# Five of seven low-part subtractions of the preparation go from VectorE to GpSimd, around its gathers of edge rows

## The edit

Groups 0 to 4 are subtracted on GpSimd: 0, 1 and 2 ahead of its gathers of window rows, 3 and 4 between these and its gathers of window edges. VectorE keeps groups 5 and 6, with a semaphore of their own. `take_high` is not changed: for group g it waits until the low part of group g - 2 is done (`s_low`), as before.

```diff
+        s_lowdve = sem("h_low_part_ready_by_vector")
...
+            LOW_BY_POOL = 5
...
-                        sp.wait_ge(s_low, g + 1)
+                        if g < LOW_BY_POOL:
+                            sp.wait_ge(s_low, g + 1)
+                        else:
+                            sp.wait_ge(s_lowdve, g + 1 - LOW_BY_POOL)
...
+                    def low_part(g):
+                        a, b = xrange(g)
+                        pool.wait_ge(s_high, g + 1)
+                        nc.gpsimd.tensor_tensor(out=zp[:, a:b, D:2 * D], in0=rows_of(g)[:, 0:b - a, :],
+                                                in1=high[g % 2][:, 0:b - a, :], op=ALU.subtract).then_inc(s_low, 1)
+
+                    for g in range(3):
+                        low_part(g)
                     pool.wait_ge(s_row, 1)
                     gather_windows(pool, win_rows, dst, start_i, s_rowld)
+                    for g in range(3, LOW_BY_POOL):
+                        low_part(g)
                     pool.wait_ge(s_first, 1)
                     gather_windows(pool, win_src, src, first_i, s_winld)
                     gather_windows(pool, win_dst, dst, first_i, s_winld)
...
                         nc.vector.tensor_tensor(zp[:, a:b, D:2 * D], rows_of(g)[:, 0:b - a, :], high[g % 2][:, 0:b - a, :],
-                                                ALU.subtract).then_inc(s_low, 1)
+                                                ALU.subtract).then_inc(s_lowdve, 1)
...
                         row_norms(g)
-                        if g:
+                        if g > LOW_BY_POOL:
                             low_part(g - 1)
```

## The computation

```python
h = jnp.maximum(_layernorm(x, axis=-1), 0.0)          # h = relu((x - m) / sqrt(v + eps))
z = h
for l in range(2):
    weights = jax.nn.softmax(z @ envW[l] + envb[l], axis=-1)          # 4 experts
    agg = segment_sum(z[src], dst, N) / maximum(count, 1)
    combined = jnp.concatenate([agg, z], axis=-1)
    outputs = jnp.einsum('nd,kdo->nko', combined, W[l]) + z[:, None, :]
    z = relu(jnp.einsum('nk,nko->no', weights, outputs))
return x + z
```

## Where the time went without the edit

| what | before |
|---|---|
| median time, us | 1668.42 |
| time of the profiled execution, us | 1671.23 |
| its span, us | 1669.4 |
| PE busy, whole span | 1537.7 us (92%) |
| DVE busy, whole span | 882.3 us (53%) |
| ACT busy, whole span | 568.9 us (34%) |
| POOL busy, whole span | 1225.4 us (73%) |
| low part on DVE (L460), 7 of them | 14.1 us, 2019 ns each |
| last of the edge windows on DVE (L499, L500) | 69.96 to 70.73 us |
| first gather of layer one on POOL (L722) | 73.34 us |
| first matmul of TensorE in the layers (L1425) | 86.82 us |

### Profiler output for the unedited kernel

One profiled execution on the slowest core, in us unless ns is written; L12 is line 12 of the kernel. 1 busy time (PEld: TensorE's weight loads), 2 busy tenths in 40 slices (PEclk: granted clock), 3 DMA queues, 4 the chain that ended last, 5 costly groups with the idle time before them and its releaser, 6 DMA issues. The chain is left out here.

```text
span 1669.4 us, 35038 instructions
## 1 busy us (share of the span) xinstructions
PE 1537.7 (92%) x8488; PEld 1107.7 (66%) x8489; DVE 882.3 (53%) x2026; ACT 568.9 (34%) x1246; POOL 1225.4 (73%) x1186
## 2 busy tenths in 40 slices
PE   1179999999999999999985699999999999999998
PEld 1056677776667777666763477777777777777775
DVE  7846666666676566667653144444444334444444
ACT  5334444444443444444330122222222222222221
POOL 2477777777777777777773777777777777777775
PEclk9999999999999999999998699999999999999999
DMA  9867677677767777777779987777777777787776
GB/s 284 316 209 214 201 224 219 211 220 226 218 201 219 215 215 219 225 218 208 212 256 350 322 248 243 238 240 243 238 234 240 228 234 237 239 239 239 245 241 193
DMA packets 157766, 393.09 MB, mean 235 GB/s; under 512 B 36717, under 2 KB 60808, under 8 KB 157732
## 3 DMA queue, kind: packets, MB, share of 16 engines
q0 software_dynamic: 92544, 302.70, 60.9%
q10 hardware_dynamic: 33576, 62.88, 10.4%
q1 hardware_dynamic: 31612, 27.07, 5.3%
HBM read 347.20 MB, written 45.37 MB: 235 GB/s over the span
## 5 line engine op out<-in xcount | busy, mean ns | idle before, releaser
L722 POOL DMA_INDIRECT ring<-zp_dram,gather_idx x1152 | 1204.9, 1046 | 391.1 <-issue 270.1
L1490 PE MATMUL agg_ps<-zp,stage 128*128 128x258 f32 x1568 | 456.1, 327 | 6.9 <-PEq L102 6.9
L1522 PE MATMUL mix_ps<-w_sb,turned_z 128*128 128x512 f32 x784 | 400.7, 611 | 9.3 <-PEq L102 9.2
L1522 PE MATMUL mix_ps<-w_sb,turned_m 128*128 128x512 f32 x784 | 389.3, 596 | 8.3 <-PEq L102 8.3
L1492 PE MATMUL agg_ps<-zp,stage 128*128 128x256 f32 x1568 | 387.7, 283 | 0.0
L1161 ACT ACTIVATE stage<-counts_sb 128x512 fp32r<-128x512 uint8 (+1 forms) x416 | 248.4, 605 | 397.5 <-ACTq L102 396.5
L1451 PE MATMUL agg_ps<-ring,onehot 128*128 x1248 | 377.5, 334 | 6.2 <-PEq L102 5.9
L1490 PEld LDWEIGHTS agg_ps<-zp,stage 128*128 128x128 f32 x1568 | 298.4, 190 | 63.2 <-issue 59.5
L1492 PEld LDWEIGHTS agg_ps<-zp,stage 128*128 128x128 f32 x1568 | 298.7, 190 | 37.9 <-issue 37.9
L1456 PE MATMUL agg_ps<-ring,onehot 128*128 x1248 | 316.1, 283 | 0.0
L1451 PEld LDWEIGHTS agg_ps<-ring,onehot 128*128 128x128 f32 x1248 | 237.3, 190 | 43.4 <-issue 42.0
(11 more groups left out here) (155 smaller groups left out, 884.1 us busy)
## 6 DMA issues: line engine op xcount, KB each, us to landing
ring<-zp_dram,gather_idx POOLq DMA_INDIRECT x1152, 3.8
zp_dram<-zp SPq DMA_DIRECT2D x7, 1792.0 KB, 7.8
a_dram<-counts_sb ACTq DMA_DIRECT2D x16, 784.0 KB, 5.0
zp_dram<-parts ACTq DMA_DIRECT2D x49, 256.0 KB, 2.7
counts_sb<-a_dram ACTq DMA_DIRECT2D x16, 784.0 KB, 7.5
zp<-zp_dram ACTq DMA_DIRECT2D x4, 1792.0 KB, 23.4
parts<-in_x ACTq DMA_DIRECT2D x48, 128.0 KB
out_x<-z_out ACTq DMA_DIRECT2D x48, 128.0 KB
```

The lines of the kernel that those rows point to most:

```text
L722: pool.indirect_dma_start(out=ring[:, k, t, 0:2 * D].bitcast(F32), out_offset=None, in_=zp_dram[l], in_offset=bass.IndirectOffsetOnAxis(ap ...
L1490: pe.matmul(agg_ps[:, bank, 0:D + 2], stage[:, g % 2, i, :], zp[:, c, D:2 * D + 2], start=c == 0, stop=True, skip_group_check=True)
L1522: mm = pe.matmul(mix_ps[i][:, :], (turned_z, turned_m)[what][:, c, :], w[:, i * HALF:(i + 1) * HALF], start=what == 0 and c == 0, stop=wha ...
```

## Forecast, written ahead of the run

The first 70 us were taken as bound by VectorE's first-edge search, then GpSimd's edge gathers until they land, with DMA busy beside. Earlier edge gathers gave 1668.4 - 1.1 = 1667.3 us, range 1664.5 to 1671.3 us.

## Timing with the edit

The edit cost 0.63% of the run time.

The changed kernel takes 1678.94 us, the median of 4 runs (1677.05 to 1681.54), beside 1668.51 us before (1668.07 to 1668.9, 4 runs): 1.0063 times as long, 95% interval 1.0049 to 1.0077. It is 10.4 us slower.

A forecast was written before the change was run, and what follows sets the result against it.

The forecast's parts named there:

- What bounds the stretch: First 70 us: VectorE finds first edges, GpSimd issues eight gathers from 51.36 us, their landing releases VectorE at 69.96 us.
- GpSimd's price: GpSimd's subtraction of 1792 columns: 3.3 us by columns, up to 4.2 us allowed for two inputs.
- the window starts "some 3 us earlier": Preparation: with five VectorE subtractions of 2.02 us gone, window starts come some 3 us earlier, as VectorE soon awaits ScalarE's norm.
- the first edges "near 49 to 50 us": Preparation: first edges known near 49 to 50 us instead of 51, just when GpSimd's subtractions after the row gathers end.
- a term of 1.1 us gained: End of preparation: edge gathers 1 to 1.5 us earlier, last stores gaining about as much; 1668.4 - 1.1 = 1667.3 us.
- The collision: Preparation: GpSimd's subtractions and VectorE's masks and casts stall each other in SBUF; edge gathers 3 to 4 us late, 1672 us.
- the tail: Whole kernel: strongest way to the other side, 1672 us; chance of slower by over 0.2% was 0.10.
- The DMA engines, said to be full in the preparation: Preparation: DMA engines carry rows in and out, fully busy from 12 to 36 us, at 0.98 from 59 to 70 us.

## Looking back

### Why the prediction was wrong

The prediction was 1667.3 us, with 1664.5 to 1671.3 us as its range, a chance of 0.81 for a change within 0.2% and 0.10 for slower by more; the kernel took 1678.94 us, 10.4 us more than before.

- What bounds the stretch was named rightly but for its last step: VectorE finds the windows' first edges, GpSimd then gathers the edges, and their landing was said to end it. The first edges came at 60.26 us in place of 50.89 us, the landing was seen at 79.19 in place of 69.96 us, and the layers began 10.1 us late; the last 0.9 us of that came with the stores of the node rows, which ran until 1.4 us behind the landing in place of 0.4 us. With 9.7 us of idle reductions put ahead of that search in the kernel before, and nothing else, the kernel took 1678.89 us: that delay is enough for the whole loss.
- GpSimd's price was right, allowed as 3.3 to 4.2 us and measured as 3.96 us. The Trainium skill, "GPSIMD Engine Reference", section 3.1, has 4497 ns for 2048 columns of a two-input add; scaled to 1792 columns that is an estimate of 3.93 us, and the trace agrees.
- The step that failed is the one that took VectorE's own operations to last as long as before, and so put what GpSimd's subtractions cost VectorE at nothing: the window starts "some 3 us earlier", the first edges "near 49 to 50 us". The main cause of the measured outcome is that certain operations of VectorE stand still while GpSimd subtracts. Its bias of the norm, seven columns and 0.17 us before the change, took 3.92, 3.14, 3.92 and 3.91 us and ended each time within 0.03 us of GpSimd's subtraction; a mask took 2.42 us in place of 1.06 us. That is 15.6 us of stops for 9.65 us of work taken away, and 3.3 us of new waiting for ScalarE, whose norm waits for the bias. The window starts came 6.1 us later and the first edges 9.4 us later, so a term of 1.1 us gained became 10.4 us lost.
- The collision was seen, but as the tail (0.10, 1672 us, edge gathers 3 to 4 us late where 9.4 us were measured), with a subtraction stretched to 5 us and one mask standing behind one. The subtraction isn't stretched at all; VectorE's side pays. One mask did stand behind a subtraction, for 1.36 us, but the collision was looked for at the large operations alone. Four of the five subtractions start on the signal of the mask, and VectorE's next operation but one behind the mask is the bias, so one of the smallest operations of the loop met all four by construction. Rows of the kernel before show this order: mask at 16.52 us, reciprocal at 17.52 us, bias at 17.75 us.
- That these stops are the cause is shown by three runs. With the second input of the bias in PSUM the bias takes 0.16 us beside the same subtractions, and the kernel 1674.72 us; the same edit without GpSimd's subtractions takes 1669.57 us, beside 1668.97 us for the kernel before. With two memsets, 3.2 to 4.1 us together, in each subtraction's place (the low parts are left out), GpSimd reads nothing, the bias takes 0.17 us with both inputs in SBUF and the kernel took 1668.66 us in one run. So it isn't GpSimd's work standing in line ahead of its gathers that costs. For the bias it is GpSimd's reading that counts; for the whole kernel the share of reading and that of the shorter pieces (a memset takes 1.59 us, a subtraction 3.96 us) aren't told apart, as casts were still stopped.
- What remained in the run at 1674.72 us is the same collision with other operations: two casts, a mask and an operation of four columns lost 11.3 us beside subtractions. The Trainium skill, "SBUF — State Buffer", section "Who interferes with whom", says both things: VectorE with two SBUF inputs contends with a GpSimd instruction that reads SBUF and not with one that only writes, and VectorE in a mode that uses two ports for one tensor (copies, casts and tensor_scalar can enter one) contends with either, the later one standing still until the first is done. The traces agree on both: 3.92 us beside a subtraction and 0.17 us beside a memset for the first, 3.54 us beside a subtraction and 1.19 us beside a memset (0.69 us alone) for a cast.
- The DMA engines, said to be full in the preparation, weren't the limit up to the first edges: with the late preparation their share fell from 1.00 to 0.84 between 12 and 36 us. Whether they would have capped a gain wasn't tested.

No run had GpSimd's subtractions without any stop of VectorE, so whether the 1667.3 us would then be reached stays open.

### What to carry to other kernels

Before elementwise work goes to GpSimd, list what VectorE runs in those microseconds, down to operations of a few columns: each that has two inputs in SBUF (the bias here), or is a cast, mask or other tensor_scalar from SBUF to SBUF, can stand until GpSimd's operation ends, and the price is what is left of GpSimd's operation, however short VectorE's own is. Put GpSimd's reads beside operations like the statistics here (2.38 us inside a subtraction, as alone) or such as read PSUM (0.16 us), or keep them short. And when work leaves an engine but its busy time in the stretch doesn't fall, look for rows of the same shape with two durations; a view of waits doesn't show them.

### What was not expected of the hardware

- The stop didn't go by size: an operation on 7 columns was held 3.75 us in the changed kernel and, with that one freed, one on 4 columns 2.86 us, while statistics of 7 x 256 columns that lay wholly inside a subtraction took 2.38 us, as alone.
- A GpSimd memset, which only writes, doesn't hold the two-input bias (0.17 us inside a memset), but holds a cast of four columns (1.42 us in place of 0.16 us), and can itself be held: beside masks and casts three of the ten memsets took 2.42, 2.02 and 1.75 us in place of 1.59 us.
- GpSimd's subtraction was never held: its five rows lie between 3.95 and 3.99 us. In every collision with it the trace has VectorE as the one that stood, and each began after the subtraction.
